# Statistics as straight code over whole channel blocks, with the weight scale from sums of magnitudes

**Profile.** One profiled execution on the slowest core, in us unless ns is written; L12 is line 12 of the kernel. 1 busy time (PEld: TensorE's weight loads), 2 busy tenths in 40 slices (PEclk: granted clock), 3 DMA queues, 4 the chain that ended last, 5 costly groups with the idle time before them and its releaser, 6 DMA issues. The chain is left out here.

```text
span 974.2 us, 13475 instructions
## 1 busy us (share of the span) xinstructions
PE 787.6 (81%) x4714; PEld 460.3 (47%) x4714; DVE 800.6 (82%) x1263; ACT 583.7 (60%) x470; POOL 107.5 (11%) x98
## 2 busy tenths in 40 slices
PE   0000000897999999999999999999999999999996
PEld 0000000454555555555555555555555555555553
DVE  7999998976978787878787878787878787878844
ACT  0223002777668686868686868686868686868410
POOL 0595000000100000000000100000000000000000
PEclk9999999999999999999999999999999999999998
DMA  9999990436988887978887988788888788876687
GB/s 353 358 373 368 380 385 3 138 136 169 255 267 249 225 257 206 258 201 252 231 256 188 251 240 255 193 252 227 255 222 257 194 251 231 259 186 165 166 215 216
DMA packets 45841, 232.41 MB, mean 239 GB/s; under 512 B 9088, under 2 KB 9216, under 8 KB 45568
## 3 DMA queue, kind: packets, MB, share of 16 engines
q1 hardware_dynamic: 36032, 181.43, 51.5%
q0 software_dynamic: 9072, 50.58, 28.5%
q10 hardware_dynamic: 720, 0.18, 0.1%
HBM read 180.39 MB, written 51.78 MB: 238 GB/s over the span
## 5 line engine op out<-in xcount | busy, mean ns | idle before, releaser
L521 PE MATMUL acc<-V,U 128*128 128x385 f16 (+1 forms) x4608 | 776.3, 331 | 17.5 <-DVE V L730 12.1
L521 PEld LDWEIGHTS acc<-V,U 128*128 128x128 f16 x4608 | 449.1, 98 | 333.5 <-issue 16.0
L407 ACT ACTIVATE sn<-acc,inv_s 128x784 f32<-128x784 f32 x128 | 117.0, 914 | 216.2 <-PE acc L521 213.0
L316 POOL DMA_DIRECT2D y<-x x63 | 54.8, 870 | 817.4 <-DVE y L799 799.3
L799 DVE SCALAR_TENSOR_TENSOR y<-y,vec,bmap 128x1568 f32<-128x1568 f32 (+1 forms) x65 | 117.4, 1809 | 8.9 <-DMA bmap<-map_rows 8.6
L365 ACT ACTIVATE u<-xb,ab 128x1624 f16<-128x1624 f32 x64 | 110.5, 1730 | 0.1
L386 ACT ACTIVATE r<-xb,ab 128x1568 f32<-128x1568 f32 x64 | 106.5, 1690 | 6.3 <-DVE ssum L737 2.6
L486 PE MATMUL csum<-mv,cst 128*128 128x32 f32 x2 | 0.6, 396 | 122.4 <-DVE mv L620 122.4
L375 ACT ACTIVATE T<-u 128x1680 f16<-128x1680 f16 x60 | 95.6, 1594 | 5.1 <-DVE D L723 5.0
L377 ACT ACTIVATE T<-T 128x1568 f16<-128x1568 f16 x60 | 90.6, 1511 | 1.9
L723 DVE TENSOR_TENSOR D<-T 128x1568 f16<-128x1568 f16 x64 | 62.4, 975 | 27.9 <-ACT T L377 27.9
(11 more groups left out here) (92 smaller groups left out, 382.1 us busy)
## 6 DMA issues: line engine op xcount, KB each, us to landing
xb<-x SPq DMA_DIRECT2D x64, 812.0 KB, 6.1
y<-x POOLq DMA_DIRECT2D x63, 784.0 KB, 8.6
out<-y SPq DMA_DIRECT2D x63, 784.0 KB, 5.6
y<-x SPq DMA_DIRECT2D x32, 784.0 KB, 6.5
bmap<-map_rows SPq DMA_DIRECT2D x32, 784.0 KB, 6.1
xb<-x SPq DMA_DIRECT2D x28, 784.0 KB, 6.2
V<-w_t SPq DMA_DIRECT2D x2, 1152.0 KB, 7.3
out<-y SPq DMA_DIRECT2D x2, 392.0 KB, 2.3
```

Of the source, the lines that this page charges most:

```text
L407: nc.scalar.activation(sn[:, b, half], acc[:, b, :, 0:N], ACT.Copy, scale=inv_s[:, b:b + 1])\
L521: last = nc.tensor.matmul(by_row(acc[:, g % 2, bank, 0:N])[:, :, lo:hi], U[:, ci, digits, k, dx, co * P:(co + 1) * P], by_row(V[:, a, ci, ...
```

**Old kernel.**

- time, median of 3: 976.32 us
- time of the profiled execution: 975.99 us
- its span: 974.2 us
- TensorE (PE) busy: 787.6 us (81%)
- VectorE (DVE) busy: 800.6 us (82%)
- ScalarE (ACT) busy: 583.7 us (60%)
- GpSimd (POOL) busy: 107.5 us (11%)
- moved by DMA: 232.41 MB

**Task.**

```python
def _L0_conv_ref(x, bn_gamma, bn_beta, conv_w, conv_b, beta_conv_b):
    mean = jnp.mean(x, axis=(0, 2, 3), keepdims=True)
    var = jnp.mean(jnp.square(x - mean), axis=(0, 2, 3), keepdims=True)
    xn = (x - mean) * lax.rsqrt(var + EPS)
    xn = xn * bn_gamma[None, :, None, None] + bn_beta[None, :, None, None]
    t = jnp.where(xn >= 0.0, 1.0, 0.0)
    t = jnp.where(xn <= 0.0, -1.0, t).astype(xn.dtype)
    xc = jnp.clip(xn, -1.0, 1.0)
    c_sum = jnp.sum(xc * t, axis=1, keepdims=True)
    c_cnt = jnp.sum(jnp.abs(t), axis=1, keepdims=True)
    y = _conv_nchw(t, conv_w, STRIDE, PAD) + conv_b[None, :, None, None]
    ones_k = jnp.ones((1, 1, K, K), x.dtype)
    b_sum = _conv_nchw(c_sum, ones_k, STRIDE, PAD) + beta_conv_b[0]
    b_cnt = _conv_nchw(c_cnt, ones_k, STRIDE, PAD) + beta_conv_b[0]
    return y * (b_sum / b_cnt)

x = x + _L0_conv_ref(_gn(x), bn_gamma, bn_beta, conv_w, conv_b, beta_conv_b)
```

**Change tried.** The first stage alone changes. A load brings a whole channel block (128 x 3136) instead of half of one, and four such buffers go round. The first two loads of x are issued before the two loads of the weights. `bn_stats` runs on seven pieces of 448 elements to a block; image 0 alone, which is loaded last in the layout of the second stage, keeps eight of 392. The loop is written out; the `bn_aggr` of a block is issued after the second piece of the next block and writes to `mv` itself, so that the copy from `mvt` goes. The scale of the weights comes from the sum of the magnitudes instead of from the largest: ScalarE takes the absolute values, and TensorE adds them over the partitions and the nine taps with a matrix of ones, in place of VectorE's two reductions and GpSimd's reduction over partitions. The rest of the computation of the scale stands after the eighth block, and the copies of its result after the twelfth.

```diff
--- before.py
+++ after.py
@@ -34,6 +34,9 @@
 NB = HPX // SQ
 
 TERMS = tuple((ci, digits, dx) for ci in range(CT) for dx in (1, 0, 2) for digits in range(2))
+PIECES = 7
+PIECE = H * W // PIECES
+
 LAST_PARTS = ((0, N // 2), (N // 2, N))
 
 
@@ -76,11 +79,11 @@
         vec = sb("vec", [P, 3, CT])
         bb = sb("bb", [P, 1])
         one = sb("one", [1, 1])
+        ones = sb("ones", [P, P])
         inv_s = sb("inv_s", [P, CT])
         inv_8 = sb("inv_8", [P, CT])
         st = sb("st", [P, 2, CT, 8, 6])
         mark = sb("mark", [P, 2, CT])
-        mvt = sb("mvt", [P, 2, CT, 2])
         mv = sb("mv", [P, NI, CT, 2])
         AB = sb("AB", [P, NI, 2, CT])
         eps = sb("eps", [P, 2])
@@ -93,6 +96,7 @@
         scratch = V[:, :, :, :, :, :].rearrange("p a c k h n -> p (a c k h n)").bitcast(F32)
         wt = scratch[:, 0:CT * 9 * C].rearrange("p (c a b o) -> p c a b o", c=CT, a=3, b=3)
         wtmp = scratch[:, CT * 9 * C:CT * 9 * C + 6 * 3 * C].rearrange("p (k b o) -> p k b o", k=6, b=3)
+        wabs = scratch[:, CT * 9 * C:2 * CT * 9 * C].rearrange("p (c t o) -> p c t o", c=CT, t=9)
         mxb, scl = (bmap[:, 0, k * C:(k + 1) * C] for k in range(2))
 
         acc = ctx.enter_context(nc.psum_tensor("acc", [P, 2, 2, 512], F32))
@@ -103,11 +107,11 @@
         w_in = [sem(f"w_in{c}") for c in range(CT)]
         vec_in, cst_in = sem("vec_in"), sem("cst_in")
         x_in = [sem(f"x_in{g}") for g in range(G4)]
-        y_in = [sem(f"y_in{g}") for g in range(G4)]
+        s_in = [[sem(f"s_in{a}{c}") for c in range(CT)] for a in range(2)]
         y_out = [sem(f"y_out{g}") for g in range(G4)]
         x_added = [sem(f"x_added{g}") for g in range(G4)]
-        stats_read, aggr_done, mv_done = sem("stats_read"), sem("aggr_done"), sem("mv_done")
-        wmax, wall, wrow, wscale = sem("wmax"), sem("wall"), sem("wrow"), sem("wscale")
+        stats_read, aggr_done = sem("stats_read"), sem("aggr_done")
+        w_abs, wall, wrow, wscale = sem("w_abs"), sem("wall"), sem("wrow"), sem("wscale")
         w_pool, w_act, scale_ready = sem("w_pool"), sem("w_act"), sem("scale_ready")
         step, dev_ready, grp = sem("step"), sem("dev_ready"), sem("grp")
         var_ready, root_out, coef_ready = (
@@ -130,17 +134,27 @@
 
         WA = 13
         WP = 15
-        STAT_LOADS = 16 * (NI // 2)
 
         def arrived(n):
 
-            return STAT_LOADS + 16 * n
+            return 16 * n + 16
 
         def at_least(eng, s, value):
 
             if not (isinstance(value, int) and value <= 0):
                 eng.wait_ge(s, value)
 
+        def stat_image(k):
+
+            pair, at = divmod(k, 4)
+            return NI - 2 - 2 * pair + (at < 2), int(at < 2), at % 2
+
+        def stat_buffer(a, c):
+
+            if a:
+                return y[:, 2 * c:2 * c + 2].rearrange("p g f -> p (g f)")
+            return xb[:, c].rearrange("p h f -> p (h f)")[:, 0:H * W]
+
         def own_rows(g):
 
             first = W * (g // 2)
@@ -159,19 +173,12 @@
 
         @block.sync
         def _(sp):
-            def stat_loads(i, even, last=False):
-
-                for a in (1, 0):
-                    for g in range(G4):
-                        if not isinstance(i, int) or i > 0:
-
-                            sp.wait_ge(stats_read, 8 * i - 8 + G4 * (1 - a) + g + 1)
-                        if a:
-                            sp.dma_start(y[:, g], x_v[even + 1, g % 2, g // 2]).then_inc(y_in[g], 16)
-                        elif last:
-                            load_rows(x_rows[0], g)
-                        else:
-                            sp.dma_start(own_rows(g), x_v[even, g % 2, g // 2]).then_inc(x_in[g], 16)
+            def stat_load(k):
+
+                m, a, c = stat_image(k)
+                if k >= 4:
+                    sp.wait_ge(stats_read, k - 3)
+                sp.dma_start(stat_buffer(a, c), x_rows[m, c]).then_inc(s_in[a][c], 16)
 
             def load_rows(src, g):
 
@@ -179,12 +186,16 @@
                 first = (HR - 1) * W * h
                 sp.dma_start(xb[:, g % 2, h], src[g % 2, :, first:first + XR * W]).then_inc(x_in[g], 16)
 
+            stat_load(0)
+            stat_load(1)
             for c in range(CT):
                 sp.dma_start(wt[:, c], w_v[:, c].rearrange("p (a b o) -> p a b o", a=3, b=3)).then_inc(w_in[c], 16)
-            stat_loads(0, NI - 2)
-            with sp.Fori(1, NI // 2 - 1) as i:
-                stat_loads(i, i * -2 + (NI - 2))
-            stat_loads(NI // 2 - 1, 0, last=True)
+            for k in range(2, 2 * NI - 2):
+                stat_load(k)
+            for c in range(CT):
+                sp.wait_ge(stats_read, 2 * NI - 5 + c)
+                for g in (c, 2 + c):
+                    load_rows(x_rows[0], g)
 
             def crow_load(m):
 
@@ -284,9 +295,6 @@
                 done[0] += 1
 
 
-            pool.wait_ge(wmax, 1)
-            nc.gpsimd.partition_all_reduce(mxb[:, :], scl[:, :], P, bass.bass_isa.ReduceOp.max)\
-              .then_inc(wall, 1)
             pool.wait_ge(wscale, 1)
             for ci in range(CT):
                 w0, w1, w2 = (wt[:, ci, d] for d in range(3))
@@ -323,6 +331,11 @@
                 act.dma_start(vec[:, k, :], v).then_inc(vec_in, 16)
             act.dma_start(bb[:, :], beta_b.to_broadcast([P, 1])).then_inc(vec_in, 16)
 
+            for c in range(CT):
+                act.wait_ge(w_in[c], 16)
+                nc.scalar.activation(wabs[:, c].rearrange("p t o -> p (t o)"),
+                                     wt[:, c].rearrange("p a b o -> p (a b o)"), ACT.Abs).then_inc(w_abs, 1)
+
 
             for ci in range(CT):
                 w0, w1, w2 = (wt[:, ci, d] for d in range(3))
@@ -408,7 +421,7 @@
                   .then_inc((snap1, snap2)[half], 1)
 
             act.wait_ge(coef_ready, 1)
-            act.wait_ge(pads, 4)
+            act.wait_ge(pads, 5)
             act.wait_ge(scale_ready, 2)
             coefficients(0, 0)
             sign(0, 0, 0)
@@ -473,6 +486,13 @@
         @block.tensor
         def _(pe):
 
+            pe.wait_ge(pads, 2)
+            for c in range(CT):
+                pe.wait_ge(w_abs, c + 1)
+                for t in range(9):
+                    last = nc.tensor.matmul(acc[:, 0, 0, 0:C], ones[:, :], wabs[:, c, t], start=(c + t == 0),
+                                            stop=(c == CT - 1 and t == 8))
+            last.then_inc(wall, 1)
             pe.wait_ge(wrow, 1)
             for c in range(CT):
                 last = nc.tensor.matmul(box[:, c:c + 1], mxb[0:1, c * P:(c + 1) * P], one[:, :],
@@ -481,7 +501,6 @@
 
             pe.wait_ge(cst_in, 16)
             grouped = cst[:, C_GROUP:C_GROUP + P]
-            pe.wait_ge(mv_done, NI // 2 - 1)
             pe.wait_ge(aggr_done, 2 * NI)
             nc.tensor.matmul(csum[:, 0:NI * CT], grouped, mv[:, :, :, 0].rearrange("p n c -> p (n c)"),
                              start=True, stop=True).then_inc(grp, 1)
@@ -592,47 +611,54 @@
 
 
             nc.vector.memset(one[:, :], 1.0).then_inc(pads, 1)
+            nc.vector.memset(ones[:, :], 1.0).then_inc(pads, 1)
             nc.vector.memset(u[:, :, 0:UR:UR - 1], 0.5).then_inc(pads, 1)
             nc.vector.memset(crow[:, :], 0.0).then_inc(pads, 1)
             nc.vector.memset(eps[:, 0:1], GN_EPS)
             nc.vector.memset(eps[:, 1:2], BN_EPS).then_inc(pads, 1)
 
-            for c in range(CT):
-                dve.wait_ge(w_in[c], 16)
-                chain(nc.vector.tensor_reduce((scl, mxb)[c][:, :], wt[:, c].rearrange("p a b o -> p o (a b)"),
-                                              AX.X, ALU.max, apply_absolute_value=True))
-            nc.vector.tensor_tensor(scl[:, :], scl[:, :], mxb[:, :], ALU.max).then_inc(wmax, 1)
-
-
-            def statistics(i, last=False):
-                for o, a in enumerate((1, 0)):
-                    for g in range(G4):
-                        c, h = g % 2, g // 2
-                        dve.wait_ge((x_in, y_in)[a][g], 16 * i + 16)
-                        for k in range(4):
-                            ins = nc.vector.bn_stats(st[:, a, c, 4 * h + k],
-                                                     (own_rows(g), y[:, g])[a][:, k * N:(k + 1) * N])
-                        ins.then_inc(stats_read, 1)
-                    for c in range(CT):
-
-                        dve.wait_ge(stats_read, 8 * i + G4 * o + 3 + c)
-                        nc.vector.memset(mark[:, a, c:c + 1], 0.0)
-                        nc.vector.bn_aggr(mv[:, a, c, :] if last else mvt[:, a, c, :], st[:, a, c])\
-                          .then_inc(aggr_done, 1)
-                if not last:
-                    dve.wait_ge(aggr_done, 4 * i + 4)
-                    nc.vector.tensor_copy(mv[:, bass.ds(NI - 2 - 2 * i, 2)], mvt[:, :]).then_inc(mv_done, 1)
-
-            statistics(0)
+            def aggregate(k):
+
+                m, a, c = stat_image(k)
+                dve.wait_ge(stats_read, k + 1)
```

(41 more changed lines are left out.)

**Predicted.** VectorE was taken to bound the first stage: 22 + 120.6 + 6.3 = 149 us to the last aggregate, the rest only shifting, so 976.3 - 9.3 = 967 us; range 961 to 972 at 8 in 10.

**Outcome.** Run time went down by 1.4%.

The changed kernel takes 963.0 us (median of 4; 962.03 to 963.29) against 976.32 us for the kernel before; the median of all four executions of the kernel before in this comparison, 976.85 us, is raised by one of 2300.8 us and is not used. The ratio is 0.986, 95% interval 0.9845 to 0.9876: faster, by 13.3 us. The profiled execution took 963.27 us with a span of 961.4 us.

What follows compares the result with a forecast made beforehand.

Steps and rivals of the forecast that it cites:

- That VectorE is the limit and the loads keep ahead: First stage: VectorE busy 77.98 of 80 us between 60 and 140 us, while DMA moves 372 GB/s; whether loads stay ahead counts.
- If loads were the limit: First stage, rival case: 1.61 MB at 372 GB/s is 4.3 us a block; gain falls to 4 or 5 us.
- The start: First stage: first block lands near 7 us, second 11, third near 22 behind the weights; VectorE idle some 7 us.
- The cost of a block: First stage, VectorE: 4.02 us for each of the 30 remaining blocks, against 4.23 us before.
- The fixed cost saved by longer pieces: Statistics of a block: seven longer pieces read the same elements and save one fixed cost, perhaps 0.07 us.
- Copy and loop: First stage, VectorE: the copy and the loop's turn go, saving about 0.15 us a block.
- The scale: First stage, VectorE's computation of the weight scale: some 6.3 us, against 7.5 us before.
- The strongest way to the other side: First stage, four whole-block buffers: VectorE waits about 0.6 us on 30 blocks, 18 us; time 985 us; slower given 0.02.
- The second stage: All after the last aggregate, some 816 us: should only shift.

**Why the forecast held, and where its terms were off.**

**The main cause.** The kernel became 13.3 us faster because the first stage, which takes the statistics and ends with the last `bn_aggr` (the last aggregate), got 13.62 us shorter. VectorE is the limit there, and the largest part of the gain is that it lost the seams between its pairs of images. In the kernel before, nearly every pair ended with a wait for the aggregates, a copy of eight elements and a turn of the loop, up to 1.9 us together. With only that taken out of the kernel before, the last aggregate came 7.04 us earlier and the time fell from 976.26 to 967.94 us. That is half of the 13.62 us.

**The rest of the gain, by runs that undid one part of the changed kernel each.** With the computation of the scale in one place again the stage was 2.64 us longer; with eight pieces to a block 1.97 us; with the largest magnitude back on VectorE 1.88 us; with the weights loaded first -0.02 us. With the 7.04 us this makes 13.5 of 13.62 us. The parts were not all measured on the same base: loop, copy and the old place of `bn_aggr` put back into the changed kernel, where the loop makes four turns and not six, cost 4.75 us. So the sum fits, but the split is good to some two microseconds. Whole blocks in place of half ones were not undone alone.

**That VectorE is the limit and the loads keep ahead** was right. The forecast was less sure of the second half: a block every 4.02 us asks 400 GB/s of the loads, which seemed to leave little above the 372 seen between 60 and 140 us. The 372 GB/s was what VectorE asked for, not what the loads could give; after the change it was 397 GB/s between 60 and 125 us, with VectorE busy for 64.90 of 65 us, and 425 between 40 and 60. The kernel before had shown as much, in a stretch that the forecast did not use:

```profile
20.00:40.00 20.00, 1.01 (x4) 0.93 (x4) 18.41 (x44) 0.00 (x0) 5.27 (x3) 1.00 1.02 424
```

If loads were the limit, the forecast put the gain at 4 or 5 us, without a working; by its own terms 30 blocks of 4.33 us behind 22 us end at 152 us, which is a gain of 6 us with the scale hidden behind the loads and none with its 6.3 us added. The loads are not far off: at 425 GB/s a block of 1.61 MB takes 3.8 us, an estimate, against VectorE's 3.92.

**The start** was right: the third block of x, whose load comes behind the weights, was forecast for 22 us and began at 21.92. It also explains why 8.0 us of reductions of the weights taken off VectorE brought so little. VectorE now stands idle for 6.19 us there, and with the reductions back it worked through that gap: the last aggregate came only 1.88 us later.

**The cost of a block** was the mis-sized term: forecast 4.02 us for each of 30 blocks, measured 3.92, or some 3 us over the stage. (Two slips of the forecast's arithmetic are of no account: a block took 135.15 / 32 = 4.22 us before and not 4.23, and its own sum ends 9.1 us earlier and not 9.3.) The fixed cost saved by longer pieces was close (0.07 us forecast; with eight pieces again a block took 0.07 us more over the stage). Copy and loop were put at 0.15 us a block; taken out of the kernel before alone they gave 7.04 / 32 = 0.22, put back into the changed kernel 4.75 / 32 = 0.15.

**The scale**, VectorE's computation of the weights' powers of two, was forecast at 6.3 us and took 4.71. The forecast gives no working for it; 7.55 us less the 1.10 us of wait for TensorE is near it. Not foreseen was that a 1.87 us operation would fall to 0.23 us at its new place, where GpSimd had just finished an instruction. This term and the block's were both too high, so the last aggregate came at 144.34 us and not at 149, and the forecast of 967 us was high for that reason.

**The strongest way to the other side**, 0.6 us of waiting on each block because a whole block must be read before its buffer is loaded again, did not come: behind the start of the third block VectorE's waits show no load at all.

**The second stage** only shifted, as forecast: 817.1 us of span behind the last aggregate against 816.2, within the 815.2 to 817.1 of all runs.

**What to carry to other kernels.**

In a stage that one engine limits, count the seams as well as the work: the wait, the tiny copy and the loop turn between two rounds gave 7.0 us here, and 8.0 us of reductions taken off the engine gave 1.9. Before taking work off the limiting engine, look whether it would stand idle at that place anyway; what was taken away then shows up as a wait for a load. A small operation on VectorE took eight times as long with GpSimd busy beside it (1.87 against 0.23 us), so its place counts.

**What the runs showed of the hardware.**

**Small VectorE operations waited for GpSimd's instruction.** In the kernel before, a copy of eight elements began at 73.33 us and ended at 74.38; later copies of the same form, with GpSimd idle, took 0.17 us. Its row, a later one, and GpSimd's beside the first:

```profile
73.33 1.05 DVE L624 COPY mv<-mvt 128x8 f32 x1 [0.33 <-DVE mvt L620]
90.81 0.17 DVE L624 COPY mv<-mvt 128x8 f32 x1 [0.34 <-DVE mvt L620]
```

```profile
72.54 1.81 POOL L305 TENSOR_TENSOR V<-V 128x768 f32<-128x768 f32 x1
```

GpSimd's instruction ended at 74.35 us, 0.03 us before the copy. The changed kernel repeats it: its operation at 64.24 us took 0.71 us and ended at 64.95, GpSimd's instruction of that moment at 64.92:

```profile
63.12 1.80 POOL L316 TENSOR_TENSOR V<-V 128x768 f32<-128x768 f32 x1
```

The operation right behind it, a `tensor_scalar` on 56 x 56 elements, took 0.23 us in the pause of 1.01 us that GpSimd then made, against 1.87 us beside GpSimd in the kernel before. The Trainium skill, "SBUF — State Buffer", section "Who interferes with whom", says that copies and `tensor_scalar` can take a pair of ports that VectorE shares with GpSimd, and that the later one is then blocked until the other's instruction ends. The trace agrees, with an end 0.03 us behind GpSimd's in both cases. The `bn_stats` beside the same instructions were not held up: in the changed kernel they took 605 ns each from 22 to 45 us, before GpSimd began, and 606 to 607 ns from 67 to 100 us beside it.

**The clock column did not follow the pace of the first products.** In the changed kernel the granted clock reads 0.50 (1.2 GHz) at the start of the second stage: TensorE's sums had ended near 28 us, and the clock still read 1.00 (2.4 GHz) from 29 to 31 us and 0.50 from 33 us on. In the kernel before it reads 1.00 there. The first twelve products took the same in both, the eight below and four others with 519 ns each. The first 3.8 us of products by form (busy us, mean ns), before and then after, and the two kernels' stretches (PEclk behind POOL's column):

```profile
L521 PE MATMUL acc<-V,U 128*128 128x385 f16 x8 | 3.0, 530 | 0.0
```

```profile
L540 PE MATMUL acc<-V,U 128*128 128x385 f16 x8 | 3.0, 525 | 0.0
```

```profile
171.70:175.50 3.80, 3.76 (x12) 1.60 (x12) 3.73 (x8) 3.77 (x4) 0.00 (x0) 1.00 0.69 203
```

```profile
158.00:161.80 3.80, 3.69 (x12) 1.60 (x12) 3.73 (x7) 3.77 (x4) 0.00 (x0) 0.50 0.64 202
```

Later products of the same forms took 330 to 343 ns in the kernel before (177 to 180 us) and 330 in the changed one (163.3 to 166.3 us), both at 1.00. Why the first twelve were slow under a reading of 1.00 no run shows.

The lower mean clock on the page (0.927 against 0.996) was no loss here: it comes from a stretch in which TensorE was nearly idle. The span behind the last aggregate was 815.2 to 817.1 us in the five runs at 0.923 to 0.927 and 816.2 to 816.9 us in the three at 0.994 to 0.996.
